# A masked attention and a sparse sum in one loop: left plus right on ScalarE, low parts on VectorE, gates and sigmoid inside the loop

### What does this kernel compute?

```python
# x: (1354, 256), adj: (1354, 1354); called with layernorm(x) and adj twice, the result is added to x
def _L3_gnn_ref(x, adj_a, adj_b, W_sa, a_sa, W_gcnb, b_gcnb, Wa, ba, Wb, bb):
    type_sum_a = adj_a @ x
    type_sum_b = adj_b @ x
    attn_a = jax.nn.sigmoid(jnp.concatenate([type_sum_a, x], axis=1) @ Wa.T + ba)
    attn_b = jax.nn.sigmoid(jnp.concatenate([type_sum_b, x], axis=1) @ Wb.T + bb)
    h = x @ W_sa
    Hd = h.shape[1]
    s_left = h @ a_sa[0, :Hd]
    s_right = h @ a_sa[0, Hd:]
    scores = s_left[:, None] + s_right[None, :]
    e = jnp.where(adj_a != 0, jnp.exp(-jax.nn.leaky_relu(scores, 0.01)), 0.0)
    attn = e / (jnp.sum(e, axis=1, keepdims=True) + 1e-05)
    x_a = attn @ h
    x_b = adj_b @ (x @ W_gcnb) + b_gcnb
    return jax.nn.sigmoid(attn_a * x_a + attn_b * x_b)
```

### Which lines change?

Left plus right moves from VectorE to ScalarE (eleven activations with a bias of one column each, into one of two buffers `z`), the low part of the adjacency from GpSimd to VectorE; GpSimd has no more work in the stage. ScalarE takes these sums one tile ahead. The output of a tile is finished in the loop, two tiles behind: VectorE adds the bias and forms the arguments of the gates, ScalarE takes them as a hyperbolic tangent of half the argument, VectorE forms the sum, ScalarE the closing sigmoid in the same manner, and VectorE adds half of it to `x`, which has had 0.5 added at the start. VectorE takes the statistics of the finished row tile there too, and the last mixture is told that they are known (`known=True`). Right is now multiplied before left.

```diff
...
+        def two_before(t):
+            i, s, u = t
+            return None if isinstance(i, int) and i < 2 else (i - 2, s - 1, u)
+        def following(t):
+            i, s, u = t
+            return i + 1, s + u, 1 - u
+        ENDS = [(NT - 2, (NT - 2) // 2, NT % 2), (NT - 1, (NT - 1) // 2, (NT - 1) % 2)]
...
@@ -1207,17 +1215,17 @@
         @block.tensor
         def _(pe):
             pe.wait_ge(loaded, 64)
+            for k in range(NT):
+                for c in range(DC):
+                    ins = pe.matmul(pright[:, 2 * k:2 * k + 2], ht[:, c, k * P:(k + 1) * P], a_right[:, c, :],
+                                    start=(c == 0), stop=(c == DC - 1))
+            ins.then_inc(right_ready, 1)
             for a in range(0, NP, BANK):
                 size = min(BANK, NP - a)
                 for c in range(DC):
                     ins = pe.matmul(pleft[:, a:a + size], a_left[:, c, :], ht[:, c, a:a + size],
                                     start=(c == 0), stop=(c == DC - 1))
             ins.then_inc(left_ready, 1)
-            for k in range(NT):
-                for c in range(DC):
-                    ins = pe.matmul(pright[:, 2 * k:2 * k + 2], ht[:, c, k * P:(k + 1) * P], a_right[:, c, :],
-                                    start=(c == 0), stop=(c == DC - 1))
...
-        @block.gpsimd
-        def _(pool):
-            pool.wait_ge(loaded, 64)
-            def add_bias(t):
-                i, s, u = t
-                pool.wait_ge(xb_used[u], s + 1)
-                pool.sem_inc(begun, 1)
-                own = xb[:, bass.ds(i, 1), 0:D]
-                pool.tensor_tensor(own, own, bias[:, :].unsqueeze(1), ALU.add).then_inc(biased, 1)
-            def body(t, prev):
-                i, s, u = t
-                pool.wait_ge(adj_high, i + 1)
-                pool.sem_inc(begun, 1)
-                high, low = adj_parts[u]
-                pool.tensor_tensor(low[:, :, :], adj[u][:, :, :], high[:, :, :].bitcast(F32), ALU.subtract) \
-                    .then_inc(adj_ready[u], 1)
-                if prev is not None:
-                    add_bias(prev)
-            add_bias(tiles(pool, NT, body))
         @block.scalar
         def _(act):
-            act.wait_ge(left_ready, 1)
-            act.copy(left[:, :], pleft[:, 0:NP]).then_inc(left_copied, 1)
-            def xb_out(t):
-                i, s, u = t
-                act.wait_ge(xb_ready[u], s + 1)
-                act.copy(xb[:, i, :], pb[u][:, 0:WB]).then_inc(xb_used[u], 1)
-            def exponent(t):
-                i, s, u = t
-                act.wait_ge(z_step, 2 * i + 2)
-                if not (isinstance(i, int) and i < 2):
-                    act.wait_ge(e_low, i - 1)
-                act.activation(e[u][:, :, :], z[:, :, :], ACT.Exp, scale=-1.0).then_inc(exp_done, 1)
-            def body(t, prev):
+            def split_adj(t):
                 i, s, u = t
                 act.wait_ge(adj_in[u], 16 * (s + 1))
                 act.wait_ge(xb_ready[u], s)
                 act.copy(adj_parts[u][0][:, :, :], adj[u][:, :, :]).then_inc(adj_high, 1)
-                if prev is None:
-                    exponent(t)
-                else:
-                    xb_out(prev)
+            def gates(t):
+                i, s, u = t
+                act.wait_ge(gate_asked, i + 1)
+                act.activation(gate[u][:, :], asked[u][:, :], ACT.Tanh, scale=0.5).then_inc(gate_done, 1)
+            def add_ends(t):
+                i, s, u = t
+                if not (isinstance(i, int) and i < 2):
+                    act.wait_ge(exp_done, i - 1)
+                own = left[:, bass.ts(i, P)]
+                for k in range(NT):
+                    ins = act.activation(z[u][:, k, :], own, ACT.Identity, bias=right[:, k:k + 1])
+                ins.then_inc(z_ready, 1)
+            def exponent(t):
+                i, s, u = t
+                act.wait_ge(z_bent, i + 1)
+                if not (isinstance(i, int) and i < 2):
+                    act.wait_ge(e_low, i - 1)
+                act.activation(e[u][:, :, :], z[u][:, :, :], ACT.Exp, scale=-1.0).then_inc(exp_done, 1)
+            def scale_own(t):
+                i, s, u = t
+                act.wait_ge(den_step, 4 * i + 4)
+                act.mul(mix[u][:, :], pa[u][:, 1:D + 1], own_part[u][:, 0:1]).then_inc(xa_used[u], 1)
+            def split_e(t):
+                i, s, u = t
                 act.wait_ge(e_masked[u], s + 1)
                 act.wait_ge(xa_ready[u], s)
                 act.copy(e_parts[u][0][:, :, :], e[u][:, :, :]).then_inc(e_high, 1)
-                if not (isinstance(i, int) and i == NT - 1):
-                    exponent((i + 1, s + u, 1 - u))
-            xb_out(tiles(act, NT, body))
-            act.wait_ge(gate_asked, 2)
-            act.activation(gate[:, :, :], gate[:, :, :], ACT.Sigmoid).then_inc(gate_done, 1)
-            act.wait_ge(mixed, 2 * NT)
-            act.activation(xa[:, :, :], xa[:, :, :], ACT.Sigmoid).then_inc(sig_done, 1)
+            def sigmoid(t):
+                i, s, u = t
+                act.wait_ge(mixed, i + 1)
+                act.activation(sig[u][:, :], mix[u][:, :], ACT.Tanh, scale=0.5).then_inc(sig_done, 1)
+            def body(t, prev):
+                old = two_before(t)
+                split_adj(t)
+                if prev is None:
+                    act.wait_ge(left_ready, 1)
+                    act.copy(left[:, :], pleft[:, 0:NP]).then_inc(left_copied, 1)
+                    act.wait_ge(left_copied, 1)
+                    act.wait_ge(right_taken, 1)
+                    add_ends(t)
+                if old is not None:
+                    gates(old)
+                if not (isinstance(t[0], int) and t[0] == NT - 1):
+                    add_ends(following(t))
+                exponent(t)
+                if old is not None:
+                    scale_own(old)
+                split_e(t)
+                if old is not None:
+                    sigmoid(old)
+            tiles(act, NT, body)
+            for t in ENDS:
+                gates(t)
+                scale_own(t)
+                sigmoid(t)
 
         @block.vector
         def _(dve):
-            dve.wait_ge(loaded, 64)
+            dve.tensor_scalar(g.x[:, :, :], g.x[:, :, :], 0.5, None, ALU.add).then_inc(halved, 1)
             dve.wait_ge(right_ready, 1)
             dve.tensor_copy(right[:, :], pright[:, 0:2 * NT].rearrange("p (n a) -> p n a", a=2)[:, :, 0]) \
                .then_inc(right_taken, 1)
-            dve.wait_ge(right_taken, 1)
-            dve.wait_ge(left_copied, 1)
-            def xa_out(t):
-                i, s, u = t
-                dve.wait_ge(xa_ready[u], s + 1)
-                dve.tensor_scalar(den[u][:, :], pa[u][:, 0:1], 1e-5, None, ALU.add).then_inc(den_step, 1)
-                dve.wait_ge(den_step, 2 * i + 1)
-                dve.reciprocal(inv[u][:, :], den[u][:, :]).then_inc(den_step, 1)
-                dve.wait_ge(den_step, 2 * i + 2)
-                dve.tensor_scalar(xa[:, i, :], pa[u][:, 1:D + 1], inv[u][:, 0:1], None, ALU.mult) \
-                   .then_inc(xa_used[u], 1)
-            def exponent(t):
-                i, s, u = t
-                dve.wait_ge(exp_done, i)
-                dve.tensor_tensor(z[:, :, :], each(left[:, bass.ts(i, P)], NT), over(right[:, :], P), ALU.add) \
-                   .then_inc(z_step, 1)
-                dve.wait_ge(z_step, 2 * i + 1)
-                dve.scalar_tensor_tensor(z[:, :, :], z[:, :, :], 0.01, z[:, :, :], ALU.mult, ALU.max) \
-                   .then_inc(z_step, 1)
-            def body(t, prev):
-                i, s, u = t
-                if prev is None:
-                    exponent(t)
-                dve.wait_ge(adj_in[u], 16 * (s + 1))
+            dve.wait_ge(loaded, 64)
+            dve.wait_ge(halved, 1)
+            def split_adj(t):
+                i, s, u = t
+                dve.wait_ge(adj_high, i + 1)
+                high, low = adj_parts[u]
+                dve.tensor_tensor(low[:, :, :], adj[u][:, :, :], high[:, :, :].bitcast(F32), ALU.subtract) \
+                   .then_inc(adj_ready[u], 1)
+            def ask(t):
+                i, s, u = t
+                dve.wait_ge(xb_ready[u], s + 1)
+                dve.tensor_tensor(xb[u][:, :], pb[u][:, 0:WB], bias[:, :], ALU.add).then_inc(xb_used[u], 1)
+                dve.wait_ge(xb_used[u], s + 1)
+                dve.tensor_tensor(asked[u][:, :].unsqueeze(1), xb[u][:, D:WB].unsqueeze(1), ex[:, bass.ds(i, 1), 2:4],
+                                  ALU.add).then_inc(gate_asked, 1)
+            def mask(t):
+                i, s, u = t
                 dve.wait_ge(exp_done, i + 1)
                 dve.scalar_tensor_tensor(e[u][:, :, :], adj[u][:, :, :], 0.0, e[u][:, :, :], ALU.not_equal, ALU.mult) \
                    .then_inc(e_masked[u], 1)
-                if not (isinstance(i, int) and i == NT - 1):
-                    exponent((i + 1, s + u, 1 - u))
```

(109 more changed lines are left out.)

### Where does the old version spend its time?

The page is one execution under the profiler, slowest core; times in us unless marked ns, Lnnn a source line. Parts: engine busy times, 40 slices in busy tenths (PEclk is TensorE's granted clock), DMA queues, the critical chain, the costliest instruction groups (busy, mean ns, idle before and its releaser), DMA issues. The chain is left out here.

```text
span 2038.8 us, 38441 instructions
## 1 busy us (share of the span) xinstructions
PE 1753.8 (86%) x12926; PEld 1642.3 (81%) x12926; DVE 1420.5 (70%) x2654; ACT 1093.2 (54%) x1814; POOL 578.4 (28%) x364
## 2 busy tenths in 40 slices
PE   6898696899993749699999987999996787499997
PEld 4696596899993636699999987999994577499997
DVE  4564666788885565899999985555553299656664
ACT  2332333689881314577767754666663244356674
POOL 0110211354440000324242302444420055034552
PEclk9898897899996869899999987999998789689999
DMA  1220224478621410100000023444112121424432
GB/s 55 74 82 19 72 85 135 134 219 256 175 34 41 131 60 0 59 21 29 15 28 14 15 103 126 147 131 149 26 18 52 34 72 57 155 76 127 129 80 45
DMA packets 54232, 167.22 MB, mean 82 GB/s; under 512 B 7264, under 2 KB 34272, under 8 KB 46528
## 3 DMA queue, kind: packets, MB, share of 16 engines
q1 hardware_dynamic: 30128, 134.94, 19.0%
q0 software_dynamic: 18240, 24.92, 7.0%
q10 hardware_dynamic: 5776, 6.24, 0.9%
HBM read 144.18 MB, written 23.28 MB: 82 GB/s over the span
## 5 line engine op out<-in xcount | busy, mean ns | idle before, releaser
L1640 PE MATMUL mix_pup<-mix_rows_t,mix_up 128*128 128x128 f32 x4432 | 518.9, 278 | 2.8 <-ACT mix_rows_t L1701 2.8
L1640 PEld LDWEIGHTS mix_pup<-mix_rows_t,mix_up 128*128 128x128 f32 x4432 | 511.2, 194 | 4.7 <-ACT mix_rows_t L1701 4.7
L1953 DVE TENSOR_TENSOR mix_down<-mix_w_down,mix_down 128x2048 fp32r<-128x2048 f32 (+1 forms) x95 | 202.3, 2129 | 161.4 <-ACT mix_down L1736 160.1
L2026 POOL DMA_INDIRECT slot_out<-mix_y,mix_ids x95 | 154.1, 1622 | 401.9 <-ACT mix_y L1710 272.8
L2017 POOL DMA_INDIRECT mix_rows<-slot_rows,mix_ids x95 | 205.6, 2164 | 184.7 <-DMA slot_rows<-mix_xn 75.6
L77 PE MATMUL mix_pout<-mix_down,mix_h_t 128*128 128x256 f32 x702 | 206.2, 294 | 2.7 <-ACT mix_y L1710 1.5
L79 PE MATMUL mix_pout<-mix_down,mix_h_t 128*128 128x256 f32 x702 | 198.3, 282 | 0.0
L78 PE MATMUL mix_pout<-mix_down,mix_h_t 128*128 128x256 f32 x702 | 198.2, 282 | 0.0
L1075 ACT CAST heads_att_t<-heads_turned 128x512 fp32r<-128x512 f32 (+1 forms) x352 | 132.2, 461 | 107.9 <-PE heads_turned L1023 107.9
L1565 ACT COPY mix_up<-mix_w_up 128x1800 f32 (+2 forms) x95 | 160.5, 1689 | 35.0 <-issue 34.2
L1736 ACT CAST mix_down<-mix_w_down 128x2048 fp32r (+1 forms) x95 | 167.5, 1763 | 11.6 <-PE mix_pout L79 11.6
(11 more groups left out here) (341 smaller groups left out, 3792.9 us busy)
## 6 DMA issues: line engine op xcount, KB each, us to landing
mix_w_down<-in_w_down SPq DMA_DIRECT2D x24, 1024.0 KB
mix_w_up<-in_w_up SPq DMA_DIRECT2D x16, 1028.0 KB, 5.2
mix_w_up<-in_w_up SPq DMA_DIRECT2D x8, 2048.0 KB, 7.7
att_adj<-in_adj_rows SPq DMA_DIRECT2D x22, 704.0 KB, 4.1
mix_w_up<-in_w_up SPq DMA_DIRECT2D x8, 1536.0 KB, 6.4
spread_adj<-in_adj_t SPq DMA_DIRECT2D x11, 704.0 KB, 4.0
heads_mask<-in_adj_rows SPq DMA_DIRECT2D x11, 704.0 KB, 4.1
gat_adj<-in_adj_t SPq DMA_DIRECT2D x11, 704.0 KB, 4.1
```

What stands on the lines that cost most here:

```text
L1640: ins = pe.matmul(pup[b][k][:, (m - m0) * P:(m - m0 + 1) * P], up[u][:, w:w + P], rows_t[u][:, c, :], start=(c == 0), stop=(c == DC - 1))
L1953: dve.tensor_tensor(low[:, :].unsqueeze(1), weights.down[:, bass.ds(own_side, 1), 0:KH * D], high[:, :].bitcast(F32).unsqueeze(1), ALU.sub ...
L2026: pool.indirect_dma_start(out=acc[:, :], out_offset=bass.IndirectOffsetOnAxis(ap=ids[:, j:j + 1], axis=0), in_=y[u][:, :], in_offset=None, ...
```

### How long did it take before?

| what | us |
|---|---|
| median of three executions | 2036.45 (2036.27 to 2036.78) |
| the profiled execution, its own time | 2042.4 |
| its span in the trace | 2038.8 |
| the stage of the change, first load of the adjacency to the end of the addition to `x` | 1607.71 to 1759.87 |
| TensorE, product `pa` of one tile (33 matmuls) | 1730.79 to 1735.00 |
| VectorE busy in 1631 to 1686 / 1686 to 1708 | 54.28 of 55 / 21.37 of 22 |
| TensorE busy in the same stretches | 45.01 / 17.77 |
| ScalarE busy in the same stretches | 22.76 / 9.16 |
| TensorE, VectorE, ScalarE busy in 1745 to 1760 | 0.00, 11.51, 2.77 of 15 |

### What happened to the run time?

The edit cost 0.6% of the run time.

The changed kernel takes 2050.37 us (median of four, 2048.33 to 2050.64) against 2036.59 us before: a ratio of 1.006, 95% interval 1.0048 to 1.0072. It is slower by 13.8 us, clear of that interval and inside the range that was given. The profiled execution took 2050.17 us, its span is 2048.4 us.

A forecast was written before the change was run, and what follows sets the result against it. The prediction took a ring between VectorE and ScalarE, about 13.3 us per tile, to bound the loop. Plus 26 for the loop, plus 3 at the start, minus 15 at the end, minus 3 next stage: plus 11, 2047 us (2036 to 2060).

The forecast's parts named there:

- The loop: First to last mask of the stage: about 127 us instead of 101, plus 26 us.
- the ring: Per tile, VectorE's work to the gates, ScalarE's gates, additions and exponential, then the mask: about 13.3 us with hops.
- Eleven activations of 128 numbers: ScalarE's left plus right for a tile: 0.284 us each, as in the hidden layer, or 3.1 us.
- The start: First mask 3 us later, since left is made after right and ScalarE adds twice before the first exponential.
- The end: Last mask to end of stage: about 14 us instead of 29.2, minus 15 us.
- The next stage: Perhaps 3 us saved after this stage, as statistics are there already and TensorE rests less before it.
- The strongest other way: Activations at 0.2 us, ring 12.3 us, next stage begins at the higher clock: 2031 us, faster; faster was given 0.11.

### Why was the prediction right?

**The main cause of the measured outcome is the order of ScalarE's program.** ScalarE asks for the gates of two tiles back before it adds left and right, and those gates come late in VectorE's turn. So 3.3 us of additions, which need nothing that VectorE has still to make, start only when VectorE has hardly any work left but the mask behind them. A mask comes every 13.1 us (39.27 us for the three intervals from 1710.25 to 1749.52) instead of 10.5 us, and VectorE waits 4.0 us in each. With these additions moved ahead of the gates, and nothing else, a mask comes every 10.0 us and the kernel takes 2027.4 us instead of 2050.4, less than the kernel before, which took 2037.7 us in the same comparison.

**The loop.** The prediction followed a ring: a mask, VectorE's work up to the gates' argument, ScalarE's gates, additions and exponential, then the next mask. It gave the ring 13.3 us, and 26 us more for the loop; measured were 13.1 and 20.7 us. Eleven activations of 128 numbers were taken at 3.1 us, from the mean of the hidden layer (0.284 us each); they took 3.33. The ring was right, by its mechanism and nearly by its size; the sum forgot that the last tile has no following one. Its interval has no additions and took 9.6 us (1749.52 to 1759.12), which is most of the 5 us by which the term was too large.

**The start.** The prediction put 3 us on the first mask; it was 7.3 us. The step that failed is the price of making right before left: the prediction gave it and ScalarE's two rounds of additions 3 us together, and the order alone cost 5.05 us. TensorE had waited 8.15 us for the loads, and the granted clock was 0.50 from 1611 to 1617 us after the change, which is 1.2 GHz. The 44 narrow products of right, now first, took 9.55 us; before, behind left, they ran at a granted clock of 0.96 (1619 to 1624 us) and took 5.05 us. Left came later by that, and its copy stands behind both. In the changed kernel with left alone put first again, the first mask came 5.05 us earlier, 2.2 us behind the kernel before when both are counted from the first load. TensorE before:

```profile
1611.31 7.68 PE L1213 MATMUL gat_pleft<-gat_ht,gat_a_left 128*128 128x512 f32 x12 [9.80 <-DMA gat_gate_bias<-in_b_gates]
1618.83 5.05 PE L1218 MATMUL gat_pright<-gat_a_right,gat_ht 128*128 128x2 f32 x44
```

The two stretches with their busy times and, third from the end, the granted clock, before:

```profile
1619.00:1624.00 5.00, 4.87 (x43) 4.78 (x43) 0.02 (x1) 3.88 (x3) 2.20 (x1) 0.96 0.00 0
```

And after:

```profile
1611.00:1617.00 6.00, 6.00 (x30) 6.00 (x30) 0.00 (x0) 1.36 (x1) 0.00 (x0) 0.50 0.37 151
```

**The end.** The prediction was 15 us less after the last mask: 29.2 us became 13.5, 15.8 less. The mixing, the sigmoid and the update of ten of the eleven tiles are behind the last product no longer.

**The next stage.** The prediction hoped for 3 us there, from known statistics and a TensorE that rests less. It gave 0.3: VectorE's last operation of the stage ends 12.7 us later than before (1772.58 and 1759.87 us), and the next stage's first large product begins 12.45 us later. TensorE had rested 4.32 us instead of 17.43 us, and the granted clock in the stretch that followed was 0.54 (1773 to 1787 us) instead of 0.50 (1761 to 1774 us). VectorE had its statistics early and then waited for TensorE; in the changed kernel:

```profile
1781.53 0.27 DVE L1844 TENSOR_TENSOR mix_logits<-mix_plog,mix_rstd 128x8 f32<-128x8 f32 x2 [3.89 <-PE mix_plog L1637]
...
1786.75 0.20 DVE L1844 TENSOR_TENSOR mix_logits<-mix_plog,mix_rstd 128x40 f32<-128x40 f32 x1 [3.47 <-PE mix_plog L1637]
```

So terms of +20.7, +7.3, -15.8 and -0.3 stand where +26, +3, -15 and -3 were predicted: a sum of 12 in the traces and 13.8 between the medians, against 11. The direction and the cause were forecast; that the 2047 us came so near to 2050.4 was luck, since 5 us too much for the loop stood against 4 us too little for the start and nearly 3 us that the next stage did not save.

**The strongest other way**, that ScalarE's additions take 0.2 us each, the ring 12.3 us and the next stage begins at the higher clock, did not come: they took 0.30 us each (3.33 over 11), and that stage began at a granted clock of 0.54.

**What the parts are worth.** Taking the low part of the adjacency from GpSimd to VectorE, alone on the kernel before, gave 2029.7 us against 2037.7 in the same comparison: it frees VectorE's addition of GpSimd, and that addition falls from 4.64 to 1.61 us. The changed kernel with left plus right back on VectorE took 2036.8 us. So the move of the low part is a gain by itself, and what lost it here was the place of ScalarE's additions. With that place put right the whole change gains 10.3 us (2027.4 us), only 2.3 us more than the move of the low part alone.

### What carries over to other kernels?

Where two engines hand a tile to and fro, write the two programs side by side and find every wait that comes late in the other's turn: work that needs nothing from that wait belongs ahead of it. A lower sum of busy time says little; VectorE's busy share fell here from 97% to 64% and the tile took longer, because the waits of two engines alternated. When a loop is peeled at its ends, count the intervals that differ, and when a stage begins behind a wait, put the work with many small products where TensorE already runs at the higher clock: the same 44 took 5.05 us there and 9.55 us at the lower one.

### What did the hardware show that was not expected?

VectorE and GpSimd held each other up for whole instructions. In the kernel before, GpSimd's subtraction ran from 1689.10 to 1693.22 us, and VectorE's addition began at 1690.06 and ended at 1694.70, 1.48 us after GpSimd: about its own 1.6 us behind the other. It goes the other way too: that subtraction began while VectorE's mask still ran, to 1690.15, and ended 3.07 us after it, where the first one of the stage took 3.15 us in all. GpSimd in the kernel before, the first subtraction and a later one:

```profile
1621.80 3.15 POOL L1259 TENSOR_TENSOR gat_adj_parts<-gat_adj,gat_adj_parts 128x1408 fp32r<-128x1408 f32 x1 [75.17 <-ACT gat_adj_parts L1287]
...
1689.10 4.12 POOL L1259 TENSOR_TENSOR gat_adj_parts<-gat_adj,gat_adj_parts 128x1408 fp32r<-128x1408 f32 x1 [4.41 <-ACT gat_adj_parts L1287]
```

VectorE in the kernel before:

```profile
1688.53 1.62 DVE L1339 SCALAR_TENSOR_TENSOR gat_e<-gat_adj,gat_e 128x1408 f32<-128x1408 f32 x1
1690.06 4.64 DVE L1327 TENSOR_TENSOR gat_z<-gat_left,gat_right 128x1408 f32<-128x1408 f32 x1
```

The Trainium skill (SBUF — State Buffer, section "SBUF: two separate sides") says that the port pair which these two share is an exclusive lock, held for a whole instruction, and that a VectorE operation with two inputs in SBUF takes part in it when GpSimd reads SBUF. The traces agree: the addition took 4.64 us beside the subtraction and, with the subtraction alone taken from GpSimd, 1.61 us; in that kernel the mask took 2.06 us where GpSimd's bias addition still ran, instead of 1.62.

ScalarE needs 1.36 us for 1408 numbers in one instruction, and 3.33 us for the same 1408 in eleven: about 0.2 us more for each instruction (1.97 over 10). Exp and Tanh alternate in the changed loop with no load of a table between them. The Trainium skill (ScalarE: Activation LUTs, section "Table sets: the hidden batching unit") lists both in one set; the trace agrees, with one load of 1.28 us ahead of the first exponential:

```profile
1634.66 1.28 ACT L1278 ACT_TABLE_LOAD   x1
```
